# The tail of a decoder layer on eight cores: attention, turns, logits and FFN products put in another order

**Profile.** The page is one execution under the profiler, slowest core; times in us unless marked ns, Lnnn a source line. Parts: engine busy times, 40 slices in busy tenths (PEclk is TensorE's granted clock), DMA queues, the critical chain, the costliest instruction groups (busy, mean ns, idle before and its releaser), DMA issues.

```text
span 409.2 us, 6564 instructions; the slowest of 8 cores (405.3 to 409.2 us)
## 1 busy us (share of the span) xinstructions
PE 385.8 (94%) x2373; PEld 298.9 (73%) x2373; DVE 350.3 (86%) x531; ACT 328.3 (80%) x427; POOL 59.2 (14%) x78
## 2 busy tenths in 40 slices
PE   4668899999999999999999999999999999999976
PEld 3526577768777787778777877787778777787764
DVE  3428979889999999999999998999999999995562
ACT  1427688899998997998799879987998998973741
POOL 2111106003320121111111111001101401102000
PEclk9996999999999999999999999999999999999989
DMA  7999999999999999996999899989999899599001
GB/s 144 333 339 342 330 340 337 335 338 324 328 332 338 340 308 323 342 344 241 318 332 328 316 324 327 327 308 296 320 344 367 259 315 352 189 270 295 29 2 45
DMA packets 18178, 119.86 MB, mean 293 GB/s; under 512 B 2581, under 2 KB 3343, under 8 KB 4069
## 3 DMA queue, kind: packets, MB, share of 16 engines
q1 hardware_dynamic: 17282, 118.37, 87.2%
q0 software_dynamic: 864, 1.07, 1.2%
HBM read 118.80 MB, written 0.63 MB: 292 GB/s over the span
## 4 chain that ended last, share of the span: by engine, by line
PE 86%; DMA 4%; DVE 4%; ACT 2%; SPq 2%; issue 1%; DVEq 0%
PE proj L416 40%; PE acc L465 19%; PE t_pre L485 6%; DMA raw<-in_w 4%; PE y_ps L565 4%; PE t_pre L397 2%; PE t_mix L540 2%; PE proj L427 2%; PE seg_ps L551 2%; PE proj L465 2%; PE acc L829 2%; PE y_ps L397 1%; DVE w_lo L1217 1%; PE proj L769 1%; ACT w_hi L865 1%
## 5 line engine op out<-in xcount | busy, mean ns | idle before, releaser
L1217 DVE TENSOR_TENSOR w_lo<-raw,w_hi 128x2048 fp32r<-128x2048 f32 x60 | 137.6, 2325 | 11.2 <-ACT w_hi L865 11.2
L865 ACT CAST w_hi<-raw 128x2048 fp32r<-128x2048 f32 x60 | 113.5, 1913 | 9.0 <-DMA raw<-in_w 9.0
L416 PE MATMUL proj<-w_hi,h_hi 128*112 128x512 f32 x240 | 100.4, 418 | 6.9 <-DVE w_lo L1217 6.9
L416 PE MATMUL proj<-w_lo,h_hi 128*112 128x512 f32 x240 | 95.5, 398 | 0.0
L416 PE MATMUL proj<-w_hi,h_lo 128*112 128x512 f32 x240 | 95.2, 397 | 0.0
L1213 DVE SCALAR_TENSOR_TENSOR w_lo<-raw,gnw,w_hi 128x1024 fp32r<-128x1024 f32 x64 | 78.2, 1277 | 0.7 <-ACT w_hi L859 0.7
L859 ACT ACTIVATE w_hi<-raw,gnw 128x1024 fp32r<-128x1024 f32 x64 | 69.8, 1148 | 0.0
L1297 DVE SCALAR_TENSOR_TENSOR conv<-t_pre,par,conv 128x111 f32<-128x111 f32 (+2 forms) x240 | 59.6, 323 | 3.7 <-ACT conv L900 3.7
L416 PEld LDWEIGHTS proj<-w_hi,h_hi 128*112 128x112 f32 x240 | 42.3, 176 | 20.8 <-issue 7.9
L375 POOL TENSOR_TENSOR skip<-hid,rows 112x512 f32<-112x512 f32 x16 | 29.9, 1869 | 185.2 <-ACT hid L914 185.2
L416 PEld LDWEIGHTS proj<-w_lo,h_hi 128*112 128x112 f32 x240 | 42.3, 176 | 14.0
(11 more groups left out here) (214 smaller groups left out, 481.7 us busy)
## 6 DMA issues: line engine op xcount, KB each, us to landing
raw<-in_w SPq DMA_DIRECT2D x108, 1024.0 KB, 14.2
raw<-in_ctx_t SPq DMA_DIRECT2D x1, 1504.0 KB, 15.4
raw<-in_ctx_n SPq DMA_DIRECT2D x1, 1500.0 KB
raw<-in_w SPq DMA_DIRECT2D x1, 512.0 KB, 8.0
decay<-in_x SPq DMA_DIRECT2D x2, 224.0 KB, 3.7
hid<-in_ffn_bias POOLq DMA_DIRECT2D x1, 448.0 KB, 9.7
out_x<-base SPq DMA_DIRECT2D x1, 224.0 KB, 2.3
out_x<-base SPq DMA_DIRECT2D x2, 112.0 KB, 2.0
```

Source lines behind the costliest of these rows:

```text
L416: mm = pe.matmul(dst, l[:, k, :], w(u)[:, cols(j)], start=first and j == 0 and n == 0, stop=last and j == len(k_tiles) - 1 and n == 2)
L865: nc.scalar.copy(hi_of(u)[:], raw_slot(u)).then_inc(hi_done, 1)
L1217: tt(lo_of(u)[:], raw_slot(u), hi_of(u)[:].bitcast(F32), ALU.subtract).then_inc(lo_done, 1)
```

**Starting point.**

- time, median of 3: 409.97 us
- profiled execution, its own time: 411.01 us
- its span on the slowest core (core 2): 409.2 us
- spans of the 8 cores: 405.3 to 409.2 us
- busy over the span: PE, DVE, ACT: 94%, 86%, 80%
- core 2, 382.2 to 387.7 us (attention): PE, DVE, ACT busy: 5.44, 2.73, 5.41 us
- core 2, 391.0 to 395.0 us (routing): PE, DVE, ACT busy: 1.86, 2.70, 1.43 us
- DMA share of 378.8 to 403.7 us: 0.17 and less
- a sign pass of one FFN unit (L863, ACT), mean: 1.91 us
- copy of half the output scales (L1195, ACT), mean: 0.68 us

**Reference program.**

```python
# x (8, 112, 1024), ctx (8, 375, 1024), float32; ln = layer norm without weights
x = x + mamba_mixer(ln(x), ...)        # 8 groups; ends in ygr @ out_proj_w.T, 8192 -> 1024
q = ln(x)
x = x + softmax(q @ ctx.T) @ ctx       # cross attention, one head, 375 keys
z = ln(x)
routing = softmax(z @ gate_w.T)        # 8 experts
x = x + (z * (routing @ in_scale)) @ sign(weight).T * (routing @ out_scale) + bias
```

**Modification.** On TensorE each attention quarter is followed by the turn of an earlier one, the logits' first four steps come ahead of the last turn, the mean row comes behind the logits, and two of the warming products go. The two scale products come ahead of the FFN, in banks of their own. Within each FFN unit and output part all products with the high part come before those with the low part, and the first waits for the high part only. ScalarE makes two of the four sign passes behind the high parts of the activations. VectorE adds and takes the score maximum in one instruction, and centres both halves behind the logits. The last output units use parts of 512 columns, and only the very last splits its second half in two.

```diff
--- before.py
+++ after.py
@@ -31,6 +31,7 @@
 NE = 8
 MASKED = -1e30
 TINY = 1e-37
+LEAST = -3.4e38
 HALF = 512
 TPH = HALF // P
 HPH = HPG // 2
@@ -47,17 +48,16 @@
 N_MIX = 1 + G * SLOTS
 N_FFN = 4
 N_UNITS = N_MIX + N_FFN
-WARM_SOFTMAX, WARM_LN2, WARM_LOGITS, WARM_ROUTE = 9, 1, 4, 1
+WARM_SOFTMAX, WARM_LOGITS, WARM_ROUTE = 9, 4, 1
 QUARTER = HALF // 2
 PIECES = [(0, 2), (2, 4), (4, 6), (6, 8)]
 ROWS = 32
 STORES = [(0, HALF), (HALF, HALF + QUARTER), (HALF + QUARTER, D)]
 SPARE_HI = 2
 WARM_START = 5
-WARM_Z = 1
 WHOLE_FIRST = 4
 LOGIT_COLS = 48
-LAST_PARTS = [(0, 384), (384, 768), (768, 1024)]
+LAST_PARTS = [(0, HALF), (HALF, HALF + QUARTER), (HALF + QUARTER, D)]
 RAW = 8
 RING_HI, AHEAD_HI = 6, 5
 RING_LO, AHEAD_LO = 4, 3
@@ -227,7 +227,7 @@
 
         last_banks = [proj[0], proj[1], seg_ps]
         at_banks = [y_ps, seg_ps, proj[0], t_mix]
-        f_banks = [acc[0], acc[1], t_pre]
+        f_banks, os_banks = [acc[0], acc[1], t_mix], [t_pre, proj[1]]
 
         def piece_of(k):
 
@@ -457,17 +457,20 @@
                     pe.wait_ge(exp_done, BLOCKS * G)
                 kt = [2 * j, 2 * j + 1]
                 last = last_group and j == N_OUT - 1
-                dst = list(zip(last_banks, LAST_PARTS)) if last_group else list(zip(acc, [(0, HALF), (HALF, D)]))
+                if last:
+                    dst = list(enumerate(zip(last_banks, LAST_PARTS)))
+                else:
+                    dst = list(enumerate(zip(proj if last_group else acc, [(0, HALF), (HALF, D)])))
                 order = [(n, d) for d in dst for n in range(2)] if last else [(n, d) for n in range(2) for d in dst]
-                for n, (bank, (lo, hi)) in order:
+                for n, (part, (bank, (lo, hi))) in order:
                     k = kt[n]
                     for m, (l, w) in enumerate([(y_hi, hi_of), (y_lo, hi_of), (y_hi, lo_of)]):
                         mm = pe.matmul(bank[0:S, 0:hi - lo], l[:, k, :], w(u)[:, n * D + lo:n * D + hi],
-                                       start=(g in (0, G - 1) and k == 0 and m == 0),
+                                       start=(g in (0, G - 1) and k == 0 or part == 2 and n == 0) and m == 0,
                                        stop=(g >= G - 2 and k == KG - 1 and m == 2))
                     if last and n == 1:
                         mm.then_inc(x1_out, 1)
-                    if last and n == 1 and bank is last_banks[1]:
+                    if last and n == 1 and part == 1:
                         turn_x1(0)
                 if not last:
                     mm.then_inc(unit_done, 1)
@@ -734,7 +737,7 @@
             def out_scales(h):
 
                 r = slice(ROWS * h, ROWS * (h + 1))
-                pe.matmul(proj[h][0:S, :], tall_route[r, :], half(tall_scales[1], h)[r, :], start=True, stop=True).then_inc(os_mm, 1)
+                pe.matmul(os_banks[h][0:S, :], tall_route[r, :], half(tall_scales[1], h)[r, :], start=True, stop=True).then_inc(os_mm, 1)
 
             def sum_gate():
 
@@ -778,28 +781,34 @@
             mm.then_inc(pt_mm, 1)
             pe.wait_ge(pt_copied, 1)
             pe.wait_ge(ctx_rows_in, 16)
-            for q in range(4):
+            def attend(q):
+
                 for c in range(CK):
                     mm = pe.matmul(at_banks[q][0:S, 0:QUARTER], prob_t[:, c, :],
                                    quarter(ctx_rows[:, c, :], q), start=(c == 0), stop=(c == CK - 1))
                 mm.then_inc(at_mm, 1)
 
-
+            def route_logits(copies, lo, hi):
+
+                pe.wait_ge(z_copied, copies)
+                for k in range(lo, hi):
+                    mm = pe.matmul(proj[0][0:S, 0:LOGIT_COLS], stream_t[:, k, :], gate_w[:, k * NE:k * NE + LOGIT_COLS],
+                                   start=(k == 0), stop=(k == KD - 1))
+                return mm
+
+            attend(0)
+            attend(1)
             turn_quarter(0)
+            attend(2)
             turn_quarter(1)
+            attend(3)
             turn_quarter(2)
-            keep_warm(proj[1], WARM_LN2)
+            pe.wait_ge(pad_set, 1)
+            route_logits(1, 0, 4)
             turn_quarter(3)
-            keep_warm(proj[1], WARM_Z)
-            pe.wait_ge(pad_set, 1)
-            for k in range(KD):
-                if k in (0, 4, 6):
-                    pe.wait_ge(z_copied, {0: 1, 4: 2, 6: 3}[k])
-                if k == 6:
-                    spread_mean()
-                mm = pe.matmul(proj[0][0:S, 0:LOGIT_COLS], stream_t[:, k, :], gate_w[:, k * NE:k * NE + LOGIT_COLS],
-                               start=(k == 0), stop=(k == KD - 1))
-            mm.then_inc(lg_mm, 1)
+            route_logits(2, 4, 6)
+            route_logits(3, 6, KD).then_inc(lg_mm, 1)
+            spread_mean()
             keep_warm(t_pre, WARM_LOGITS)
             pe.wait_ge(lg_exp, 1)
             pe.transpose(proj[1][:, 0:S], wide_exp, ident[0:S, 0:S]).then_inc(rt_mm, 1)
@@ -814,27 +823,29 @@
                                    start=True, stop=True)
                     if j:
                         mm.then_inc(is_mm, 1)
+            out_scales(0)
+            out_scales(1)
+
+            def ffn_products(f, dst, cols, last):
+
+                for x, ready in ((y_hi, xs_hi_done), (y_lo, xs_lo_done)):
+                    for j in range(KD // 2):
+                        k = f // 2 * KD // 2 + j
+                        if k % 2 == 0:
+                            pe.wait_ge(ready, piece_of(k) + 1)
+                        mm = pe.matmul(dst[0:S, 0:cols.stop - cols.start], x[:, k, :],
+                                       ffn_sign(N_MIX + f)[:, j * HALF + cols.start:j * HALF + cols.stop],
+                                       start=(k == 0 and x is y_hi), stop=(k == KD - 1 and x is y_lo))
+                if last:
+                    mm.then_inc(f_mm, 1)
+
             for f in range(N_FFN):
-                kh, o = f // 2, f % 2
-                u = N_MIX + f
-                pe.wait_ge(hi_done, place[u] + 1)
-                for b, (lo, hi) in enumerate(STORES):
-                    if lo // HALF != o:
-                        continue
-                    for j in range(KD // 2):
-                        k = kh * KD // 2 + j
-                        if k in (0, 2, 4, 6):
-                            pe.wait_ge(xs_lo_done, piece_of(k) + 1)
-                        for n, x in enumerate([y_hi, y_lo]):
-                            mm = pe.matmul(f_banks[b][0:S, 0:hi - lo], x[:, k, :],
-                                           ffn_sign(u)[:, j * HALF + lo - o * HALF:j * HALF + hi - o * HALF],
-                                           start=(k == 0 and n == 0), stop=(k == KD - 1 and n == 1))
-                    if kh:
-                        mm.then_inc(f_mm, 1)
+                pe.wait_ge(hi_done, place[N_MIX + f] + 1)
                 if f == 1:
                     pe.wait_ge(xs_done, len(PIECES))
-                    out_scales(0)
-                    out_scales(1)
+                for b, (lo, hi) in enumerate(STORES):
+                    if lo // HALF == f % 2:
+                        ffn_products(f, f_banks[b], slice(lo % HALF, lo % HALF + hi - lo), f >= 2)
 
         @block.scalar
         def _(act):
@@ -1167,18 +1178,17 @@
                 copy_x1(n)
 
 
-            act.wait_ge(mx_done, 4)
+            act.wait_ge(mx_done, 3)
             nc.scalar.activation(prob, prob, ACT.Exp, bias=small[:, 13:14], scale=small[:, 2:3],
                                  accum_out=small[:, 14:15]).then_inc(ex_done, 1)
             act.wait_ge(pt_mm, 1)
             nc.scalar.copy(prob_t.rearrange("p c i -> p (c i)"), proj[1][0:LC, 0:CK * S]).then_inc(pt_copied, 1)
-            for f in range(N_FFN - 1):
+            for f in range(N_FFN // 2):
                 split_hi(N_MIX + f)
 
             for bank, lo, hi in ((t_pre, 0, 4), (acc[1], 4, 6), (y_ps, 6, 8)):
                 act.wait_ge(z_turned, hi // 2)
                 nc.scalar.copy(stream_t[:, lo:hi, :], turned(bank)[:, 0:hi - lo, :]).then_inc(z_copied, 1)
-            split_hi(N_MIX + N_FFN - 1)
             act.wait_ge(lg_own, 4)
             act.wait_ge(route_cleared, 1)
             nc.scalar.activation(wide_exp.rearrange("p (r e) -> p r e", r=P // ROWS)[:, :, 0:NE],
@@ -1189,10 +1199,12 @@
             for n, (lo, hi) in enumerate(PIECES):
                 act.wait_ge(xs_done, n + 1)
                 nc.scalar.copy(y_hi[:, lo:hi, :], centred[:, lo:hi, :]).then_inc(xs_hi_done, 1)
+            for f in range(N_FFN // 2, N_FFN):
+                split_hi(N_MIX + f)
             act.wait_ge(final_scale, 1)
             for h in range(2):
                 act.wait_ge(os_mm, h + 1)
-                nc.scalar.activation(half(out_scale, h), proj[h][0:S, :], ACT.Copy, scale=small[:, 19:20])\
+                nc.scalar.activation(half(out_scale, h), os_banks[h][0:S, :], ACT.Copy, scale=small[:, 19:20])\
                     .then_inc(os_copied, 1)
 
         @block.vector
@@ -1272,6 +1284,8 @@
```

(9 more changed lines are left out.)

**Effect.** The edit saved 0.89% of the run time.

The changed kernel took 406.31 us (median of 8 runs), the kernel before 409.89 us (median of 8): a ratio of 0.9911 with a 95% interval of 0.9900 to 0.9922, 3.6 us less. In some executions further down, cores were held back over a long part of the run; numbers are then taken from the other cores, here called undisturbed, and a time only from executions without such cores.

A forecast was written before the change was run, and what follows sets the result against it. The last 40 us were taken as bound by one chain of TensorE, VectorE and ScalarE steps, not by transfers. Terms 0.5 + 0.7 + 0.5 + 1.0 + 0.2 + 0.2 = 3.1 us gave 406.6 us, range 405.2 to 408.0.

The forecast's parts named there:

- the clock: FFN's first half: the filled gap might spare the low clock, up to 1.5 us more; falling again held a little likelier.
- the high parts covering the low ones: FFN: the order with high parts first also covers VectorE's first low parts, gaining 0.2 us.
- the wider output parts: Last output units: wider products there gain 0.2 us.
- Scale products: Middle of the FFN: the 1.11 us of scale products move into TensorE's idle time, taking 1.0 us off the path.
- Earlier first FFN product: FFN start: the high part alone starts the first product 0.5 us sooner, without waiting for the first low part.
- Score maximum in the instruction that adds: Softmax: VectorE's separate 0.55 us maximum pass goes, gaining 0.5 us if the fused pass costs what the addition did.
- Logits: Attention to logits: overlapped attention, turns and first logits half, with centring moved behind, bring logit arithmetic some 0.7 us earlier.
- The late sign passes: ScalarE in the FFN: two sign passes behind the high parts should be ready just in time for the second half.
- The other side: Logits and FFN: without two warming products the clock stays at half, costing some 4 us, ending at 410.9; slower 0.03.

**Why the prediction was right, and where it was not.**

The forecast was 3.1 us less, 406.6 us, within 405.2 to 408.0 us; measured were 406.31 us. Three of its steps missed: the clock, the high parts covering the low ones, and the wider output parts.

**The main cause.** The gain comes above all from the FFN stretch, from TensorE's first FFN product to VectorE's first step on its output. It took 8.68 us on six of eight cores and 7.13 us on two before, and 5.92 us on all eight after; the measured cause is 1.2 us of work taken out of it and 1.55 us of clock not lost on those six. With nothing changed but the two scale products put ahead of the FFN, where TensorE had waited, the kernel took 407.49 us against 410.02 us, 2.5 us of the 3.6 us. The move does two things: it takes 1.2 us of products out of the path, and it leaves fewer cores at half clock.

**How much of the near hit is luck.** Without any clock in it, the slowest core's tail became 2.5 us shorter, not the 3.1 us of the forecast's sum: the wider parts and the covering of the low parts fell short by 0.7 us together, and the scale products brought 0.2 us more than their share. The clock, which the sum put at nothing, brought about 1 us more. The errors pulled against each other, and that is why 406.31 us lies so near 406.6 us.

**Scale products, forecast 1.0 us.** Right in kind, a little under in size: 1.2 us (7.13 to 5.92 us on cores that kept their clock). They took 1.11 us in the profile, and the first product behind them also started late, 0.33 us ahead of the next where 0.23 us is usual.

**The clock, forecast as a little likelier to fall again.** This step missed. The FFN ran part of its stretch at half clock on six of eight cores before, which cost 1.55 us there, and on none after. The filled wait does it, but not only that. Five warming products in the wait, with no work moved, kept all eight cores at full clock in the FFN; the scale products alone left 2 of 12 cores at half clock; the order of high and low parts alone, which starts the FFN 0.43 us sooner, left 2 of 8; the changed kernel without that order left 2 of 8, and without the scale products in the wait 1 of 4; the whole change left none of 8. Ahead of the FFN TensorE was idle for 4.08 - 1.86 = 2.22 us before and 3.66 - 3.13 = 0.53 us after. In between the share of cores does not simply follow the idle time: 1.38 us idle (the scale products alone) went with 2 of 12, 0.96 us (the changed kernel without the order) with 2 of 8. The Trainium skill, TensorE: Matmul & The Clock Gate, Part 1 on the HAM clock gate, says that "the default state is throttled, and activity releases the throttle", and that one kernel shows a different number of slow products from run to run, depending on the phase of the gate when it starts. The first agrees with the two ends here, 2.22 us and 0.53 us of idle time. Of the second this case shows a like spread between cores and no test of its reason: the same instructions at the same distance gave 7.13 us on one core and 8.68 us on another.

**Why the time moved by 3.6 us and not by the 4.1 us that a core with the half clock gained.** From the first product of the last output units to the end of VectorE's last step the slowest core took 46.71 us before and 42.63 us after, 4.1 us less; without the half clock it is 4.08 - 1.55 = 2.5 us. The mean span of a core fell by 406.5 - 403.0 = 3.5 us, as if about two thirds of the cores had lost 1.55 us before, and the profile shows six of eight. The time is that of the slowest core, and what comes ahead of the tail differs from core to core: the last group's output units began at 357.8 to 360.1 us before and 357.7 to 359.3 us after. So the slowest core of an execution need not be one that lost its clock, and the gain in the time can lie between the two. This is worked out from the spans and was not tested by itself.

**Earlier first FFN product, forecast 0.5 us.** Right: it came 1.37 us after the first scaled activations before and 0.94 us after, 0.43 us. With the products put back in the order high, low, high, low in the changed kernel the time was 407.05 us, 0.7 us more, which is not clear of noise; a part of it beyond 0.4 us would be the half clock that two of eight cores showed.

**High-part products covering VectorE's work on the low parts, forecast 0.2 us within the stretch.** This did not exist. With the order put back the stretch took 5.91 us, the same. The low parts had kept pace: on a core of the kernel before that kept its clock the first four products started 0.31, 0.22 and 0.23 us apart, with no wait.

**Score maximum in the instruction that adds, forecast 0.5 us.** Right: from the score sum to the exponential 1.41 us became 0.83 us. The joined instruction took 0.54 us, as the addition alone had, and 0.08 us for the accumulator.

**Logits, forecast 0.7 us.** Right: from the first attention product to the logits 8.74 us became 8.03 us. The products were one queue on TensorE; now the turns stand between the attention quarters and the logits' first steps ahead of the last turn, and the last logits product ended 7.99 us after the first attention product in place of 8.50 us. The other 0.2 us is the centring of 0.6 us, which no longer stands ahead of the logits on VectorE. No run took the two apart.

**Wider output parts, forecast 0.2 us gained.** Wrong in sign: 0.3 us lost. With 384 columns put back the stretch to the first score product fell from 13.61 to 13.33 us. The wider products won next to nothing, 2.85 us in place of 2.87 us for a unit of the same columns, and even that went into a wait for VectorE's low parts: the second unit began 3.7 us after the first in both kernels. And the first part of the sum is now wider, so VectorE takes longer for it, 0.8 us in place of 0.6 us, while fewer columns of products cover it; TensorE stood still for it.

**The late sign passes, forecast as just in time.** Right: they ended 0.4 us or more before the FFN units that use them. The copy of the output scales behind them ended 0.14 us before VectorE's first output step. So it cost nothing yet, but a stretch shorter by more than that would have met it.

**The other side, 410.9 us with half clock through the whole FFN because two warming products went.** Did not come: the granted clock was 1.00 from the logits to the end of the FFN stretch on all eight cores. No run put these two products back alone, so what they did to the clock is not shown.

**What to carry to other kernels.**

Put independent products into TensorE's waits, not between stretches that already run back to back: the move pays once for the products and a second time where the wait had cost the next stretch its clock, which the granted clock of that stretch shows core by core. Do not expect a wider product to gain by its width alone where the columns stay the same; where a sum on another engine hangs on it, size the parts so that the products behind it last as long as the sum. And where the time is that of the slowest of eight cores, compare stretches on all of them before pricing a clock loss that only some have.

**What was not expected of the hardware.**

The half clock in the FFN is not a property of the program alone. In one execution of the kernel before, eight cores ran the same instructions at distances equal to 0.02 us, and six fell to half clock in the FFN and two did not. The scale products alone gave 5.91 us on one core and 7.47 us on another. Where a core fell in the FFN, in whatever kernel, the fall began between 0.4 us ahead of the first FFN product and 1.0 us behind it, and the clock was back at full before the FFN's second half. What decides which core falls was not found.

In every profiled execution told here nearly all cores also had a half clock at some time between 26 and 44 us, before and after alike. The tail's changes do not touch it. It may be a part of why the cores reach the tail at different times: in the kernel before, the three cores that had it for the shortest time began the last group's output units first, at 357.8 to 357.9 us, the other five at 358.2 to 360.1 us. No run tested this.
